# Decoder of twelve sublayers on one core: how the second and third mixture of experts fetch their tokens

## Chip, core and metric

One core of one Trainium2 chip runs the whole program. The metric is the time of one execution in microseconds (us), the median over runs.

## What is computed

A pre-norm decoder over 4 x 256 = 1024 tokens of 128 floats: four groups of self-attention, cross-attention and a feed-forward sublayer, each in the form x = x + f(layernorm(x)). Three of the four feed-forward sublayers are mixtures of experts. This case is about the second and third (L1_ffn and L2_ffn), which send each token to two of eight experts:

```
# L1_ffn: xt is [1024, 128], hidden width 512, silu gate
scores = xt @ gate_w.T
top_vals, top_idx = top_k(scores, 2);  top_w = softmax(top_vals)
h  = silu(einsum('td,ehd->eth', xt, w1)) * einsum('td,ehd->eth', xt, w3)
ye = einsum('eth,edh->etd', h, w2)
y  = einsum('te,etd->td', combine(top_idx, top_w), ye)

# L2_ffn: as above, with relu and biases instead of the gate
probs = softmax(xt @ gate_w.T);  topk_probs, topk_idx = top_k(probs, 2)
hidden  = relu(einsum('th,ehf->tef', xt, w1) + b1)
all_out = einsum('tef,efh->teh', hidden, w2) + b2
y = sum_k all_out[topk_idx] * topk_probs
```

The first mixture (L0_ffn) sends each token to one of 32 experts and has a shared expert beside them.

## The kernel before

Tokens lie on the 128 partitions in eight tiles (NT = 8); x and its normalised form h are [128, 8, 128]. A mixture sorts its tokens by expert into slots, and cuts the slots into blocks of 128 that belong to one expert each. The second and third mixture have 2 x 8 + 7 = 23 blocks, the first 39. Blocks are computed in order, for each: turn the block's tokens on TensorE (turn_tensor, L1774, with a copy back by ScalarE, L1810), multiply by the expert's first matrices (up_tensor, L1788 and L1790), activate (ScalarE L1848 and VectorE L1992 in the second mixture, ScalarE L1842 in the third), multiply by the last matrix (down_tensor, L1801), copy to SBUF (VectorE L1999), and scatter the rows to a scratch in memory (GpSimd, L2045). At the end the scratch is read back by token and added into x (L2021), and the next sublayer begins with its normalisation. All engines have their own queue and meet at semaphores; the order in each queue is written out by hand.

**Routing.** TensorE computes the scores (L1697). VectorE picks the experts, TensorE counts the tokens ahead of each (L1706), and place_vector works out the expert of every block (expert_of, L1905, first increment of `placed`) and the slot of every token (`slotf`, the reductions of L1913). Then map_vector turns that round: which token is in which row of which block (L1943 to L1964, with one product on TensorE, L1716); `mapped` is raised at its first list (token_of, for the gathers) and its second (scatter_to, for the scatters of results).

**How tokens come to a block.** In the first mixture, GpSimd scatters the eight tiles of h to their slots in the scratch scr_x (L2034), SyncE waits for all of them and loads four blocks with one plain transfer (x_sync, L1635); the second such load is issued right behind. In the second and third, SyncE writes h twice to another scratch, scr_h, ahead of the routing (L1651); when `mapped` is raised, GpSimd gathers the rows of the first eight blocks with an indirect transfer each (gather_gpsimd, L2057), and then, behind the scatter of block b, those of block b + 8. The tokens of a block lie in a ring of eight (xin), which is turned in groups: four blocks in the first mixture, two in the others (GB).

**Weights.** SyncE loads the expert's matrices of block after block into five buffers (L1661): 384 KB in the first mixture, 768 in the second, 514 in the third. A buffer is loaded again when the block that used it is done with L1801.

**Other work in the loops.** In the second mixture's loop VectorE and GpSimd also normalise the context for a later sublayer: behind the scatter of block 6 (and its gather) GpSimd raises the variances to a power (L273), and VectorE waits for that.

Of the kernel before, what the change touches and what calls it, by code (L numbers as in the profile page):

```python
# [8 lines left out]
P = 128  # L9
B, S, D = 4, 256, 128  # L10
T = B * S
NT = T // P
# [12 lines left out]
ALU = mybir.AluOpType  # L25
# [54 lines left out]
def program(nc, a, ctx):  # L80

    sb = lambda name, shape, dt=F32: ctx.enter_context(nc.sbuf_tensor(name, shape, dt))
    new = lambda name: ctx.enter_context(nc.semaphore(name))
    counter = lambda name, totals, step=1: Count(new(name), totals, step)
# [3 lines left out]
    h = sb("h", [P, NT, D])  # L88
# [51 lines left out]
    def bank(i, lo=0, hi=512):  # L140
        return ps[:, i, lo:hi]
# [25 lines left out]
    x_done = counter("x_done", [1] * N_SUB)  # L167
# [47 lines left out]
    def made(n):  # L215

        return {6: 8, 7: 6, 8: 7}.get(n, n)

    def parts_of(n):

        return norm_parts[made(n)]

    def tiles_of(n, part):

        count = NT // parts_of(n)
        return slice(part * count, (part + 1) * count)
# [126 lines left out]
    class Attention:  # L353
# [1142 lines left out]
        def gpsimd_step(self, pool, what, s, u):  # L1496
# [14 lines left out]
            if what == "t_var":  # L1511
# [7 lines left out]
            dict(name="L2_ffn", sub=8, experts=8, chunks=4, shared=0, choices=2, gate_at=40)]  # L1519
    blocks = [m["choices"] * NT + m["experts"] - 1 for m in MOES]  # L1520
    RING = 8
    GB = [4, 2, 2]
    groups = [-(-n // gb) for n, gb in zip(blocks, GB)]
    SLOTS = max(blocks) * P
    WS = 5
# [10 lines left out]
    r1 = sb("r1", [P, NT, 32])  # L1536
    r2 = sb("r2", [P, NT, 32])
    rcol = sb("rcol", [P, 8, NT])
    place = sb("place", [P, NT], mybir.dt.int32)
    expert_of = sb("expert_of", [P, 1], mybir.dt.int32)  # L1540

    wslot = [wring[:, 0, :], wring[:, 1, :], wring2[:, 0, :], wring2[:, 1, :], tmp[:, 0:1536]]
# [5 lines left out]
    slotf = tmp[:, 8064:8112].rearrange("p (i k t) -> p i k t", i=3, k=2)  # L1548
# [12 lines left out]
    routed_mm = counter("routed_mm", [1] * 3)  # L1561
    chosen = counter("chosen", [1] * 3)
    ranked_mm = counter("ranked_mm", [1] * 3)
    placed = counter("placed", [2, 1, 1])
    r_exp = counter("r_exp", [1] * 3)
    sorted_out = counter("sorted_out", [NT, 0, 0], 16)
    h_spill = counter("h_spill", [0, 4, 4], 16)
    hot = counter("hot", [m["choices"] for m in MOES])
    map_mm = counter("map_mm", [1] * 3)
    mapped = counter("mapped", [2] * 3)  # L1570
    x_in = [counter(f"x_in{i}", [len(range(i, groups[0], 2)), 0, 0], 16) for i in range(2)]
    x_rows = [counter(f"x_rows{i}", [0] + [sum(min(2, n - 2 * g) for g in range(i, ng, 4)) for n, ng in zip(blocks[1:], groups[1:])],
                      16) for i in range(4)]
    x_tp = counter("x_tp", groups)
    x_T = counter("x_T", groups)
# [22 lines left out]
    class Mixture:  # L1598
        def __init__(self, m, norm):
            c = MOES[m]  # L1600
            self.m, self.norm, self.name, self.sub = m, norm, c["name"], c["sub"]
            self.e, self.c, self.shared, self.gate_at = c["experts"], c["chunks"], c["shared"], c["gate_at"]
            self.choices, self.nb, self.ng, self.sh = c["choices"], blocks[m], groups[m], sh[m]
            self.relu = self.name == "L2_ffn"
            self.width = self.c * P
            self.packed = a[f"{self.name}_w"]
            self.gb, self.held = GB[m], RING // GB[m]
            at = 4608 if self.shared else 5632
            hots = tmp[:, at:at + 512 * self.choices].bitcast(BF16)
            self.row_hot = hots.rearrange("p (i j) -> p i j", j=P)  # L1610
            ids = tmp[:, at + 512 * self.choices:at + 512 * self.choices + NT * self.choices * self.nb].bitcast(BF16)
            self.ids = ids.rearrange("p (i w n) -> p i w n", w=2, n=self.nb)
# [29 lines left out]
        def sync(self, sp):  # L1642
            m, n = self.m, self.packed.shape[2]
            if not self.shared:
                sp.wait_ge(x_done.sem, x_done.at(self.sub - 1, 1))
                parts = parts_of(self.norm)
                border = tiles_of(self.norm, parts - 1).start
                for part, at in ((parts - 1, slice(0, border)), (parts, slice(border, NT))):
                    sp.wait_ge(ln_h.sem, ln_h.at(made(self.norm), part))
                    for k in range(2):  # L1650
                        sp.dma_start(scr_h[1 + k * T:1 + (k + 1) * T, :].rearrange("(t p) d -> p t d", p=P)[:, at, :],  # L1651
                                     h[:, at, :]).then_inc(h_spill.sem, 16)
            if self.relu:
                constant_rows(sp)
            sp.wait_ge(placed.sem, placed.at(m, 1))
            for b in range(self.nb):
                r = b + self.shared
                if r >= WS:
                    sp.wait_ge(down_mm.sem, down_mm.at(m, self.sh // 2 + b - WS + 1))
                expert = sp.value_load(expert_of[b:b + 1, 0:1], min_val=0, max_val=self.e - 1 + self.shared)  # L1660
                sp.dma_start(wslot[r % WS][:, 0:n], self.packed[bass.ds(expert, 1), :, :].rearrange("o p n -> p (o n)")  # L1661
                             ).then_inc(w_in[r % WS].sem, 16)
                if self.choices == 1:
                    if b == 0:
                        sp.wait_ge(sorted_out.sem, sorted_out.at(m, NT))
                        self.x_sync(sp, 0)
                    if b % self.gb == 0 and b // self.gb + 1 < self.ng:
                        self.x_sync(sp, b // self.gb + 1)
            for i in range(4):
                sp.wait_ge(y_spill[i].sem, y_spill[i].at(m, len(range(i, self.nb, 4))))  # L1670
            n = self.choices * NT
            to = backs[:, 0:n, :].rearrange("p (k t) d -> p k t d", t=NT)
            of = scr_y[1:1 + n * P, :].rearrange("(k t p) d -> p k t d", t=NT, p=P)
            for i in range(2):
                at = slice(i * NT // 2, (i + 1) * NT // 2)
                for k in range(self.choices):
                    sp.dma_start(to[:, k, at, :], of[:, k, at, :]).then_inc(gathered[i].sem, 16)
# [84 lines left out]

        def turn_tensor(self, pe, g):
            m, n = self.m, self.group(g)
            if self.choices == 1:
                pe.wait_ge(x_in[g % 2].sem, x_in[g % 2].at(m, g // 2 + 1))
            else:
                pe.wait_ge(x_rows[g % 4].sem, x_rows[g % 4].at(m, sum(self.group(q) for q in range(g % 4, g + 1, 4))))
            if g <= 1:
                pe.wait_ge(mapped.sem, mapped.at(m, 1))  # L1770
            if g:
                pe.wait_ge(x_T.sem, x_T.at(m, g))
            for k in range(n):
                ins = pe.transpose(bank(6 + g % 2, k * P, k * P + P), xin[:, self.at(g * self.gb + k), :], ident[:, :])  # L1774
            ins.then_inc(x_tp.sem, 1)
# [109 lines left out]
        def place_vector(self, dve):  # L1885

            m, e = self.m, self.e
# [23 lines left out]
            for k, choice in enumerate((comb, r2)[:self.choices]):  # L1911
                do(dve.tensor_tensor(r1[:, :, 0:e], L, choice[:, :, 0:e], ALU.mult))
                do(dve.tensor_reduce(slotf[:, 0, k, :], r1[:, :, 0:e], AX.X, ALU.add))  # L1913
            if self.choices == 1:
                dve.tensor_scalar(place[:, :], slotf[:, 0, 0, :], -1.0, None, ALU.add).then_inc(placed.sem, 1)
            else:
                self.map_vector(dve)
            if self.choices == 2:

# [107 lines left out]

        def gpsimd(self, pool):
            m = self.m
            if self.choices == 1:  # L2030
                pool.wait_ge(placed.sem, placed.at(m, 2))
                pool.wait_ge(written, 16 * 7)
                for t in range(NT):
                    pool.indirect_dma_start(scr_x, bass.IndirectOffsetOnAxis(ap=place[:, t:t + 1], axis=0),  # L2034
                                            h[:, t, :], None).then_inc(sorted_out.sem, 16)
                pool.wait_ge(mapped.sem, mapped.at(m, 1))
            else:
                pool.wait_ge(h_spill.sem, h_spill.at(m, 4))
                pool.wait_ge(mapped.sem, mapped.at(m, 1))
                for b in range(RING):  # L2040
                    self.gather_gpsimd(pool, b)
            pool.wait_ge(mapped.sem, mapped.at(m, 2))
            for b in range(self.nb):
                pool.wait_ge(y_sb.sem, y_sb.at(m, b + 1))
                pool.indirect_dma_start(scr_y, bass.IndirectOffsetOnAxis(ap=scatter_to[:, b:b + 1], axis=0),  # L2045
                                        yblk[:, self.at(b), :], None).then_inc(y_spill[b % 4].sem, 16)
                if self.choices == 2 and b + RING < self.nb:
                    self.gather_gpsimd(pool, b + RING)
                if m == 1 and b in (6, 6 + CTX_STEPS):
                    norm_gpsimd(pool, 7 + b // CTX_STEPS)  # L2050
# [1332 lines left out]
```

## Time and profile before

| | before |
|---|---|
| median of three runs | 1408.11 us (1400.82 to 1410.24) |
| the profiled execution's own time | 1408.11 us, span 1406.3 us |
| busy: TensorE, VectorE, ScalarE, GpSimd | 82%, 64%, 50%, 20% of the span |
| chain that ended last, by engine | TensorE 62%, VectorE 14%, DMA 8%, ScalarE 5%, issue 5%, SyncE 3%, GpSimd 3% |
| granted TensorE clock, mean | 0.907 |
| first, second, third mixture | around 217 to 336, 464 to 574 and 1047 to 1146 us of the span |

In the views, PE is TensorE, DVE VectorE, ACT ScalarE, POOL GpSimd and SP SyncE. Tiles have the names of the program's buffers: most of a mixture's tiles lie inside `probs`, two weight buffers inside `wring`. The chain of waits is followed back from the last instruction, so it names at each moment the work that the end waited for. A granted clock of 1.00 is the upper level of TensorE's clock (2.4 GHz); 0.5 is the lower (1.2 GHz).

### The profile page before, as it was taken

The page shows a single profiled execution, that of the slowest core. Times are in us where ns is not written, and L with a number is a line of the kernel's source. Part 1 is how long each engine was busy: PE and PEld are TensorE (multiplying, and loading weights), DVE is VectorE, ACT ScalarE, POOL GpSimd, SP SyncE. Part 2 cuts the span into 40 slices and gives each one's busy share as a digit, 9 for nine tenths or more (in the row PEclk, how much of TensorE's full clock was granted, in tenths as well). Part 3 has the DMA queues.
Part 4 walks back from the last instruction along what each step waited for, and adds up shares of the span by engine and source line. Part 5 has one row for each costly group of instructions (what it writes and reads, how often), then busy time and mean ns, then how long its engine had stood idle before and what let it go on. Part 6 is the DMA issues. An engine that isn't in the chain of part 4 may idle for free.

```text
span 1406.3 us, 26569 instructions
## 1 busy us (share of the span) xinstructions
PE 1156.6 (82%) x9417; PEld 719.1 (51%) x9423; DVE 893.2 (64%) x2330; ACT 707.1 (50%) x1446; POOL 279.6 (20%) x565
## 2 busy tenths in 40 slices
PE   4878997686596399568999999999984867989995
PEld 2334344684243299355666667666664742343333
DVE  5758975335577444786666766676643156777876
ACT  3665883222452022215665666665652525656674
POOL 2522121453010256100000000000003714212220
PEclk9788999898798699789999999999996977999996
DMA  7431243694602477100000000000015825122200
GB/s 177 105 69 44 64 130 124 211 287 146 154 2 97 153 238 241 34 1 1 1 1 1 1 1 1 1 1 1 1 45 172 267 93 132 53 57 58 53 8 15
DMA packets 88035, 114.07 MB, mean 81 GB/s; under 512 B 11089, under 2 KB 68254, under 8 KB 87438
## 3 DMA queue, kind: packets, MB, share of 16 engines
q1 hardware_dynamic: 83458, 103.26, 24.8%
q0 software_dynamic: 4448, 9.12, 2.2%
q8 instruction: 77, 1.26, 0.4%
q14 instruction: 52, 0.43, 0.1%
HBM read 85.53 MB, written 25.82 MB: 79 GB/s over the span
## 4 chain that ended last, share of the span: by engine, by line
PE 62%; DVE 14%; DMA 8%; ACT 5%; issue 5%; SPq 3%; POOL 3%; DVEq 0%; ACTq 0%; POOLq 0%
PE ps L2629 7%; PE ps L2636 7%; PE ps L1168 6%; PE ps L2644 6%; PE ps L918 4%; PE ps L2663 3%; PE ps L2670 3%; PE ps L927 3%; PE ps L1788 3%; PE ps L1080 2%; PE ps L1801 2%; PE ps L1790 2%; DMA wring<-in_L_ffn_w 2%; PE ps L1203 2%; PE ps L968 1%
## 5 line engine op out<-in xcount | busy, mean ns | idle before, releaser
L2778 DVE CUSTOM_DVE_ANT_0 wring<-ps,probs 128x768 f32<-128x768 f32 x128 | 122.5, 957 | 52.6 <-PE ps L2629 52.0
L1168 PE MATMUL ps<-probs,vaug 128*32 128x256 f32 (+1 forms) x1792 | 144.6, 397 | 12.0 <-ACT probs L1132 7.8
L2737 ACT COPY qs<-ps 128x768 f32<-128x768 f32 x128 | 102.3, 800 | 97.8 <-PE ps L2636 97.8
L273 POOL TENSOR_TENSOR rstd<-veps,mhalf 128x4 f32<-128x4 f32 (+2 forms) x28 | 26.5, 948 | 549.7 <-DVE veps L241 514.5
L1123 ACT ACTIVATE probs<-ps 128x512 f32<-128x512 f32 x192 | 104.2, 595 | 62.0 <-PE ps L968 61.7
L1000 DVE TENSOR_REDUCE mx<-ps 128x2 f32<-128x1024 f32 (+1 forms) x96 | 115.6, 1220 | 20.5 <-PE ps L918 19.5
L1127 ACT ACTIVATE probs<-ps 128x512 f32<-128x512 f32 x192 | 104.7, 594 | 40.6 <-PE ps L1080 39.4
L2719 ACT ACTIVATE wring<-wring,r 128x768 f32<-128x768 f32 x128 | 120.8, 944 | 3.3 <-DVE r L2781 3.3
L2636 PE MATMUL ps<-ident,wring 128*128 128x128 f32 x768 | 110.4, 281 | 3.2 <-DVE wring L2821 3.2
L2636 PEld LDWEIGHTS ps<-ident,wring 128*128 128x128 f32 x768 | 84.5, 141 | 39.5 <-issue 35.4
L2629 PE MATMUL ps<-probs 64*128 64x512 f32 (+1 forms) x512 | 99.9, 508 | 1.1 <-DVE r L2778 1.1
L2045 POOL DMA_INDIRECT scr_y<-probs x85 | 82.7, 973 | 78.7 <-DVE probs L1999 71.1
L988 DVE CUSTOM_DVE_ANT_0 wring<-ps,m3x 128x512 f32<-128x512 f32 x128 | 83.2, 688 | 14.3 <-PE ps L918 7.4
L918 PE MATMUL ps<-ks,qs 49*128 49x256 bf16 (+1 forms) x512 | 80.3, 352 | 13.7 <-DMA ks<-scr_first 5.7
L2644 PE MATMUL ps<-qs,ks 128*64 128x256 f32 x768 | 89.9, 383 | 0.0
L1992 DVE TENSOR_TENSOR probs<-gated,ps 128x256 f32<-128x256 f32 (+1 forms) x62 | 32.2, 519 | 90.6 <-ACT gated L1848 47.0
L1788 PE MATMUL ps<-probs,wring 128*128 128x128 f32 x428 | 79.0, 290 | 7.0 <-DMA wring<-in_L_ffn_w 5.0
L2821 DVE TENSOR_SCALAR wring<-wring,r 128x768 f32<-128x768 f32 x128 | 79.5, 621 | 4.5
L1848 ACT ACTIVATE gated<-ps 128x256 f32<-128x256 f32 (+1 forms) x62 | 28.7, 463 | 88.5 <-PE ps L1790 88.5
L1788 PEld LDWEIGHTS ps<-probs,wring 128*128 128x128 f32 x428 | 63.9, 202 | 10.6 <-DMA wring<-in_L_ffn_w 7.5
L2629 PEld LDWEIGHTS ps<-probs 64*128 64x128 f32 x512 | 44.2, 186 | 47.1 <-issue 38.1
L1168 PEld LDWEIGHTS ps<-probs,vaug 128*32 128x32 f32 x1792 | 37.0, 110 | 60.3 <-issue 56.1
(355 smaller groups left out, 2348.8 us busy)
## 6 DMA issues: line engine op xcount, KB each, us to landing
wring<-in_L_ffn_w SPq DMA_DIRECT2D x19, 768.0 KB, 6.1
wring<-in_L_ffn_w SPq DMA_DIRECT2D x32, 384.0 KB, 4.2
wring<-in_L_ffn_w SPq DMA_DIRECT2D x19, 514.0 KB, 5.1
qs<-scr_q SPq DMA_DIRECT2D x18, 192.0 KB
qs<-scr_qx SPq DMA_DIRECT2D x16, 192.0 KB
probs<-in_L_ffn_w SPq DMA_DIRECT2D x8, 384.0 KB
probs<-in_L_ffn_w SPq DMA_DIRECT2D x4, 768.0 KB
scr_k<-probs SPq DMA_DIRECT2D x21, 128.0 KB, 2.4
```

What stands on the lines that cost most here:

```text
L918: ins = pe.matmul(bank(at[r], i * self.keys, (i + 1) * self.keys), self.qv(s, c, r, ROWS_A, t * P, (t + 1) * P), self.kv(s, c, r, ROWS_A), ...
L1000: dve.tensor_reduce(out, src, AX.X, ALU.max, negate=True).then_inc(a_max.sem, 1)
L1123: act.activation(probs[:, s % 2, 2 * c + r, kt0 * S:(kt0 + 2) * S], bank(self.banks(3, k)[r]), ACT.Exp).then_inc(p_exp.sem, 1)
L1127: act.activation(probs[:, s % 2, 2 * c + r, kt0 * S:(kt0 + 2) * S], bank(4 + k % 2), ACT.Exp).then_inc(p_exp.sem, 1)
L1168: ins = pe.matmul(ps[32 * j:32 * j + 32, self.av_bank(s), q0:S], vaug[:, s % 2, kt, j, :], probs[:, s % 2, j, at:at + S - q0], start=(kt = ...
L1788: ins = pe.matmul(bank(k % 2)[:, at], gate[:, at], cols, start=True, stop=True)
L2629: ins = pe.matmul(bank(2 * j + lo // 512, 0, hi - lo), self.qT[rows, g % 2, k * P:(k + 1) * P], self.kT[rows, g % 3, lo:hi], start=True, s ...
L2636: ins = pe.transpose(self.buffer("turn", i, t * P, t * P + P), self.sc[:, i % 4, t * P:(t + 1) * P], ident[:, :])
L2644: ins = pe.matmul(self.buffer("sum", i, 0, S)[HW * j:HW * j + HW, :], self.v[:, i % 3, t, j * HW:(j + 1) * HW], self.pT[:, i % 2, j, t, :] ...
L2719: act.activation(self.sc[:, i % 4, :], self.sc[:, i % 4, :], ACT.Exp, bias=self.neg[:, i % 4:i % 4 + 1], accum_out=self.tot[:, i % 4:i % 4 ...
L2737: act.copy(self.pT[:, g % 2, j, :, k * P:(k + 1) * P], self.buffer("turn", i, 0, KV).rearrange("p (t n) -> p t n", n=P)).then_inc(self.out ...
L2778: dve.tensor_tensor_reduce(self.sc[:, s, :], src, self.maskb[:, u // (2 * PR), :], 1.0, -3.0e38, ALU.add, ALU.max, self.top[:, s:s + 1]).t ...
```

## The change

The second and third mixture fetch their tokens as the first does. When the slots are known, VectorE writes them as integers (`place`, now for both choices, 16 columns), ahead of map_vector. GpSimd scatters the eight tiles of h twice, once for each choice: sixteen indirect transfers to scr_x. SyncE loads the weights of blocks 0 to 3, waits there for all sixteen, loads groups 0 and 1 of four blocks each with a plain transfer, and goes on with the weights; each later group is loaded ahead of its use in the same queue. The gathers and the writes to scr_h are gone, and groups have four blocks in all three mixtures. The first mixture's program stays as it is.

```diff
-    GB = [4, 2, 2]
+    GB = [4, 4, 4]
...
-    place = sb("place", [P, NT], mybir.dt.int32)
+    place = sb("place", [P, 2 * NT], mybir.dt.int32)
...
-    placed = counter("placed", [2, 1, 1])
+    placed = counter("placed", [2] * 3)
-    sorted_out = counter("sorted_out", [NT, 0, 0], 16)
-    h_spill = counter("h_spill", [0, 4, 4], 16)
+    sorted_out = counter("sorted_out", [NT, 2 * NT, 2 * NT], 16)
+    h_spill = counter("h_spill", [0] * 3, 16)
...
+            self.sorted = True
+            self.early = 0 if self.shared else 3
...
             if not self.shared:
+                sp.wait_ge(x_done.sem, x_done.at(self.sub - 1, 1))
+            if not self.sorted:
                 sp.wait_ge(x_done.sem, x_done.at(self.sub - 1, 1))
                 parts = parts_of(self.norm)
...
-                if self.choices == 1:
-                    if b == 0:
-                        sp.wait_ge(sorted_out.sem, sorted_out.at(m, NT))
+                if self.sorted:
+                    if b == self.early:
+                        sp.wait_ge(sorted_out.sem, sorted_out.at(m, self.choices * NT))
                         self.x_sync(sp, 0)
-                    if b % self.gb == 0 and b // self.gb + 1 < self.ng:
+                    if b == self.early or b > self.early and b % self.gb == 0 and b // self.gb + 1 < self.ng:
                         self.x_sync(sp, b // self.gb + 1)
...
-            if self.choices == 1:
+            if self.sorted:
                 pe.wait_ge(x_in[g % 2].sem, x_in[g % 2].at(m, g // 2 + 1))
...
-            if self.choices == 1:
-                dve.tensor_scalar(place[:, :], slotf[:, 0, 0, :], -1.0, None, ALU.add).then_inc(placed.sem, 1)
-            else:
+            if self.sorted:
+                dve.tensor_scalar(place[:, 0:self.choices * NT], slotf[:, 0, 0:self.choices, :].rearrange("p k t -> p (k t)"),
+                                  -1.0, None, ALU.add).then_inc(placed.sem, 1)
+            if self.choices == 2:
                 self.map_vector(dve)
...
-            if self.choices == 1:
+            if self.sorted:
                 pool.wait_ge(placed.sem, placed.at(m, 2))
                 pool.wait_ge(written, 16 * 7)
-                for t in range(NT):
+                for t in range(self.choices * NT):
                     pool.indirect_dma_start(scr_x, bass.IndirectOffsetOnAxis(ap=place[:, t:t + 1], axis=0),
-                                            h[:, t, :], None).then_inc(sorted_out.sem, 16)
+                                            h[:, t % NT, :], None).then_inc(sorted_out.sem, 16)
...
-                if self.choices == 2 and b + RING < self.nb:
+                if not self.sorted and b + RING < self.nb:
                     self.gather_gpsimd(pool, b + RING)
```

## Rows read from the trace of the kernel before

**Rows 1.** Chain of waits, second mixture's start: start us, us, engine, tile, line
```profile
477.24 0.23 DVE probs L1913
...
479.64 2.37 DVE probs L1951 x2
...
483.50 0.19 DVE probs L1964
...
490.53 0.70 PE ps L1774 x2
...
491.77 0.77 PE ps L1788 x2
```

**Rows 2.** Timeline of GpSimd, second mixture: start, us, line, operation [idle before <-releaser]
```profile
483.82 1.06 POOL L2057 DMA_INDIRECT probs<-scr_h,probs  x1 [20.34 <-DVE probs L1964]
...
492.68 0.94 POOL L2057 DMA_INDIRECT probs<-scr_h,probs  x1 [0.30 <-issue]
...
518.52 1.68 POOL L273 TENSOR_TENSOR rstd<-veps,mhalf 128x8 f32<-128x8 f32 x1
```

**Rows 3.** Chain of waits, third mixture's start
```profile
1061.60 0.23 DVE probs L1913
...
1074.65 0.70 PE ps L1774 x2
```

**Rows 4.** Windows: busy us (instructions) of each engine, granted clock, DMA share, GB/s
```profile
491.00:496.00 5.00, 4.45 (x24) 4.26 (x23) 0.00 (x0) 2.09 (x3) 2.02 (x3) 0.55 0.23 46
...
496.00:560.00 64.00, 61.54 (x547) 60.97 (x546) 30.77 (x95) 17.18 (x34) 38.71 (x38) 1.00 0.77 259
...
1080.00:1131.00 51.00, 43.22 (x370) 41.31 (x369) 7.97 (x26) 28.30 (x98) 36.17 (x37) 1.00 0.76 234
```

**Rows 5.** Timeline of GpSimd, third mixture's loop
```profile
1083.11 0.97 POOL L2057 DMA_INDIRECT probs<-scr_h,probs  x1 [0.31 <-issue]
...
1119.04 0.97 POOL L2057 DMA_INDIRECT probs<-scr_h,probs  x1 [0.30 <-issue]
```

**Rows 6.** Timeline of TensorE, third mixture's loop
```profile
1080.46 1.06 PE L1788 MATMUL ps<-probs,wring 128*128 128x128 f32 x8
...
1084.25 1.06 PE L1788 MATMUL ps<-probs 128*128 128x128 f32 x8
...
1127.17 1.06 PE L1788 MATMUL ps<-probs,wring 128*128 128x128 f32 x8
```

**Rows 7.** Chain of waits, first mixture's start
```profile
239.66 0.18 DVE place L1915
...
240.79 1.22 POOL scr_x L2034
...
250.51 2.24 DMA scr_x<-h,place
...
255.42 1.11 PE ps L1774 x4
...
257.25 0.77 PE ps L1788 x2
```

**Rows 8.** Chain of waits, a late weight load in the first mixture
```profile
303.23 0.46 PE ps L1801 x4
...
309.61 0.49 PE ps L1788 x2
```

**Rows 9.** DMA: loads, KB, median us to landing; first, second, third mixture's loop
```profile
wring<-in_L_ffn_w SPq DMA_DIRECT2D x27, 384.0 KB, 4.3
...
probs<-scr_x SPq DMA_DIRECT2D x6, 256.0 KB, 5.6
...
DMA packets 3536, 15.90 MB, mean 300 GB/s; under 512 B 783, under 2 KB 783, under 8 KB 3532
...
wring<-in_L_ffn_w SPq DMA_DIRECT2D x12, 514.0 KB, 4.9
```

**Rows 10.** Timeline of TensorE, second mixture's loop
```profile
521.50 1.16 PE L1801 MATMUL ps<-wring,probs 128*128 128x128 f32 x8 [1.58 <-DVE probs L1992]
```

More of the change, by code:

```diff
@@ L1570, in program @@
     mapped = counter("mapped", [2] * 3)
-    x_in = [counter(f"x_in{i}", [len(range(i, groups[0], 2)), 0, 0], 16) for i in range(2)]
-    x_rows = [counter(f"x_rows{i}", [0] + [sum(min(2, n - 2 * g) for g in range(i, ng, 4)) for n, ng in zip(blocks[1:], groups[1:])],
+    x_in = [counter(f"x_in{i}", [len(range(i, n, 2)) for n in groups], 16) for i in range(2)]
+    x_rows = [counter(f"x_rows{i}", [0] * 3,
                       16) for i in range(4)]
```

## Prediction, made before the changed kernel was run

> **What bounds the kernel now.** I began with the chain of work that ended last, on the page: it runs mostly along TensorE, so a change counts where TensorE waits for something else. The diff touches the second and third mixture only, so I read those two next, each as two stretches: the wait ahead of the first block, and the loop over its 23 blocks.
>
> Ahead of the loop the chain reads the same way in both mixtures. In the second, VectorE has the slot of every token at 477.47 (end of L1913), then spends six more microseconds on turning slots into a list of tokens per block, up to L1964 at 483.69 [rows 1]. GpSimd issues the first gather 0.13 us later, at 483.82, released by L1964 [rows 2], and TensorE turns the first group of blocks at 490.53 [rows 1]. In the third the slots are there at 1061.83 and the turn is at 1074.65 [rows 3]. No other work of weight is left to do in that wait, so each microsecond of it is one of the program.
>
> In the loops two different things set the pace. In the windows, TensorE is busy 61.54 of 64 us in the second mixture's loop, but only 43.22 of 51 in the third's, both at the full granted clock [rows 4]. The third is paced by GpSimd: from the first gather inside the loop to the last, 1083.11 to 1119.04, there are 14 steps of one scatter of results and one gather, so 2.57 us a block, half of it the gather's [rows 5]. Where TensorE is not held up it needs (1084.25 - 1080.46) / 2 = 1.90 us a block; over the whole loop, from the third block's first product at 1080.46 to the last block's at 1127.17, it gets 46.71 / 20 = 2.34 [rows 6].
>
> **The change, part by part.**
>
> *Sixteen scatters in front (the cost).* A token now has to be written to memory, confirmed, and read back before TensorE may start; before, its row was written long before its slot was known. The first mixture already works this way, and its chain is the price list: the place of the tokens is ready at 239.84, the first scatter starts 0.95 us later, the last of its eight starts at 250.51, and TensorE turns the first loaded group at 255.42, 4.91 us after that [rows 7]. What the other two need is sixteen.
>
> The step between two issues: eight gathers in a row took (492.68 - 483.82) / 7 = 1.27 us each [rows 2]; the first mixture's eight scatters took (250.51 - 240.79) / 7 = 1.39, since some lasted longer, such as its first with 1.22 us [rows 7] against a gather's 0.94. Fifteen steps are therefore 19.0 to 20.8 us. VectorE is at work beside the long ones; the second mixture has two operations of L1951, 2.37 us together [rows 1], that now lie beside the first scatters. So I add some 0.8 us to 15 x 1.27 and take 19.85, between the two.
>
> By the Trainium skill's SBUF — State Buffer, "Who interferes with whom", a VectorE instruction with two SBUF inputs contends with a GpSimd instruction that reads SBUF, and the later of the two blocks until the earlier is done. If the two of L1951 held issue for all their length, the fifteen steps would be 19.0 + 2.4 = 21.4 us, and the two mixtures together some 3 us later than I forecast. The first mixture's long scatter was only some 0.3 us longer than a gather, so the trace shows a part of that rule's price.
>
> The delay of the first scatter: 0.95 us in the first mixture, 0.13 for the gather here. I take 0.95, as it is the same instruction behind the same wait. The new VectorE operation for the place is 0.18 us [rows 7], with its gap 0.2.
>
> Second mixture: 477.47 + 0.2 + 0.95 + 19.85 + 4.91 = 503.4, where TensorE turned its first group at 490.53: +12.8 us (ends: 501.6 and 504.4, so +11.1 and +13.8). Third: 1061.83 + 0.2 + 0.95 + 19.85 + 4.91 = 1087.7 against 1074.65: +13.1 (ends +11.4 and +14.0).
>
> *Four blocks a group.* The first group is now four transposes and one copy of 512 columns. From the first turn to the first product that is 257.25 - 255.42 = 1.83 us in the first mixture [rows 7] against 491.77 - 490.53 = 1.24 for two [rows 1]: +0.6 in each. Inside the loops the transposes are as many as before.
>
> *Twenty-three gathers removed in each (the gain).* In the third mixture GpSimd then has one scatter a block, half of today's step, and stops setting the pace. Next comes TensorE with 1.90, or the weights. Of these five buffers exist; one is refilled when its block is done and is needed three blocks on. In the first mixture that took 5.92 us from the end of a block (303.69) to the product that waited (309.61), which allows one block in 1.97 us with loads of 384 KB [rows 8]. That is one such case, where the load was late. A 514 KB load of the third mixture lands in 4.9 us (median), 0.6 more than the first mixture's 4.3 [rows 9], so a late one allows (5.92 + 0.6) / 3 = 2.17, and one on time leaves TensorE's 1.90. In the second mixture's loop the same queues carried 300 GB/s without holding TensorE up [rows 9]; a block of 657 kB (526 of weights, 66 in, 66 out) in 2.05 us is 320. I take 2.05, about the middle, and keep 1.90 and today's 2.34 as ends. Twenty steps: 41.0 us instead of 46.7, so -5.7 (ends -8.8 and 0).
>
> In the second mixture TensorE sets the pace, so the gathers were hidden, but for one place: GpSimd's power for the next sublayer's normalisation stands behind a scatter and a gather, VectorE waits for it, and TensorE stands 1.58 us until 521.50 [rows 2, 10]. Without that gather's 1.27 it loses 0.3: -1.3 (ends -1.6 and 0).
>
> *What I cost at nothing.* The four writes of the tokens to the other scratch go away; they are issued ahead of the routing, and the first gather was released by L1964, not by them [rows 2]. SyncE now waits for the scatters with four weight loads issued and the fifth, and the loads of groups 0 and 1, behind that wait. In the third mixture the scatters are in near 1085; the fifth load then lands near 1091 (some 1 us of issue, 4.9 of landing [rows 9]), and block 4, whose product is at 1084.25 today [rows 6], is due near 1098. In the second it lands near 509 (I scale 4.9 by 768 / 514), and four blocks of 61.54 / 23 = 2.7 us keep TensorE busy until about 516. If that cover were gone, TensorE would lose one landing of 5 to 7 us. The later loads of four blocks are issued six blocks or more ahead. VectorE's place operation pushes its list of tokens back by 0.2 us; the list is now ready some 19 us before the first block is. The clock after the longer wait: it is low at the start of a loop today too (0.55 granted over the first 5 us, so mostly the lower of its two levels, 1.2 GHz [rows 4]), and I take that stretch as unchanged; were it 3 us longer, 1.5 us in each mixture would be lost at half speed, which I leave to the high end.
>
> *The sum.* Second mixture: +12.8 + 0.6 - 1.3 = +12.1. Third: +13.1 + 0.6 - 5.7 = +8.0. Together +20.1 us, with ends of 10.1 + 3.2 = +13.3 and 14.4 + 14.6 = +29.0, and +32 with the clock. Each mixture's end leads straight to the next sublayer, so nothing takes this up. The profiled execution took 1408.11 us (span 1406.3), which is also the median of the three runs shown; the forecast is **1428 us**.
>
> **Rivals.**
>
> *Weights bound the third loop.* If the loads at a higher pace land so late that the loop stays at 2.34, the gain of 5.7 is gone: 1434 us. For it: the first mixture's loop, with smaller loads, is held up by them. Against: the second's carried 300 GB/s with larger ones.
>
> *Everything at its cheap end.* Steps of 1.27 with no slowing, a first scatter after 0.13 us, and a third loop at 1.90: and the whole stall gone: +13.3, so 1421 us, which is within 1%. For it: the undisturbed issues keep 1.27 exactly.
>
> *Scatters that cost little to issue (faster).* If GpSimd could hand over sixteen scatters in the time of one, as a queue that accepts work at once would, the first group would be there at 483.5 and 1067.9, both earlier than today: 7.0 and 6.8 us. With the other terms the sum is -7.7 - 11.9 = -19.6, so 1388 us. It decides where the step falls under about 0.6 us: 20.1 / 30 = 0.67 less than 1.27. Against it stand all rows of GpSimd's indirect transfers, none of which takes under 0.94 us [rows 2, 5, 7]. The Trainium skill's DMA: Bandwidth & Descriptors, "Anatomy of one DMA — SWDGE (gpsimd) path", would have it so: dispatch about 50 ns, and many descriptors before generating them costs noticeably; the rows here do not bear that out.
>
> *The change doesn't do what it says:* the loads of four blocks arrive late in the loop, in place of the gathers. Such a load lands in 5.6 us [rows 9]; at each of the third mixture's five later groups that would be 28 us, so 1456. Against: it is issued six blocks, over 11 us, ahead of its use.
>
> **How the numbers follow.** Forecast 0.71, weights 0.11, cheap end 0.12, faster 0.03, late loads 0.03. About 1%, 14 us, is what a measurement of this kernel can tell from no change (the three runs span 1400.8 to 1410.2). The slower cases hold 0.85, less 0.03 for the forecast's own edge under 1422: slower 0.82; within 1% 0.12 + 0.03 = 0.15; faster 0.03. The range, 1418 to 1438, takes in both ends of the sum up to part of the clock's term, and leaves out the faster case and late loads.
>
> **What would show it.** Right: in the second and third mixture sixteen scatters of scr_x with a step near 1.3 us; the first turn 25 to 26 us behind the slots instead of 13; a third loop near 2.05 us a block with TensorE waiting for weights or nothing; a second loop with TensorE as busy as today and the stall behind the power cut to some 0.3. Wrong: a step well under 1.2 us, a wait of VectorE's list or the fifth weights ahead of the first blocks, or a third loop that stays at 2.3.

## The result, and the profile after

The changed kernel takes 1428.05 us (median of 10 runs, 1424.81 to 1435.73) against 1409.35 for the kernel before, beside it on the same chip (10 runs, 1400.82 to 1412.68). The ratio is 1.0146, with a 95% interval of 1.0122 to 1.0169: slower, by 18.7 us. The forecast was 1428. The profiled execution of the changed kernel took 1431.24 us, with a span of 1429.5; it is 23.2 us longer than the span of before.

To see where the time went I read both traces by stage, with three clocks in each of the two mixtures. The first is the end of the second reduction that gives the slots (L1913 before, L1917 after); the second is TensorE's first turn of a group; the third is the start of the last scatter of results, where the loop is over. The slots, on VectorE's timeline of the changed kernel (start us, us, engine, line, operation, out<-in, count), second mixture and then third:

```profile
475.75 0.22 DVE L1917 TENSOR_REDUCE probs<-r 128x8 f32<-128x64 f32 x1
476.00 0.17 DVE L1919 TENSOR_SCALAR place<-probs 128x16 int32<-128x16 f32 x1
...
478.28 2.36 DVE L1956 TENSOR_TENSOR probs<-probs,expert_order 128x1024 bf16<-128x1024 f32 x2
...
1073.59 0.22 DVE L1917 TENSOR_REDUCE probs<-r 128x8 f32<-128x64 f32 x1
```

The sixteen scatters, on GpSimd's timeline (in brackets the idle time ahead of an instruction, and what ended it), the second mixture's first three and its last, the power, the last scatter of results; then the third's first and last, and its first two and last of results:

```profile
476.94 1.24 POOL L2039 DMA_INDIRECT scr_x<-h,place  x1 [14.86 <-issue]
478.48 1.85 POOL L2039 DMA_INDIRECT scr_x<-h,place  x1 [0.30 <-issue]
480.64 0.96 POOL L2039 DMA_INDIRECT scr_x<-h,place  x1 [0.30 <-issue]
...
497.09 0.96 POOL L2039 DMA_INDIRECT scr_x<-h,place  x1 [0.30 <-issue]
...
529.51 1.68 POOL L273 TENSOR_TENSOR rstd<-veps,mhalf 128x8 f32<-128x8 f32 x1
...
572.45 0.96 POOL L2050 DMA_INDIRECT scr_y<-probs  x1 [0.38 <-DVE probs L2004]
...
1074.77 1.24 POOL L2039 DMA_INDIRECT scr_x<-h,place  x1 [13.97 <-issue]
...
1094.92 0.96 POOL L2039 DMA_INDIRECT scr_x<-h,place  x1 [0.30 <-issue]
1107.57 0.96 POOL L2050 DMA_INDIRECT scr_y<-probs  x1 [11.69 <-DVE probs L2004]
1109.22 0.96 POOL L2050 DMA_INDIRECT scr_y<-probs  x1 [0.69 <-DVE probs L2004]
...
1151.36 0.96 POOL L2050 DMA_INDIRECT scr_y<-probs  x1 [0.54 <-DVE probs L2004]
```

Behind the last of the sixteen, the chain of waits of the changed kernel (start us, us, what), at the start of the second and of the third loop:

```profile
497.09 2.23 DMA scr_x<-h,place
499.34 2.75 DMA probs<-scr_x
502.13 1.13 PE ps L1778 x4
...
504.01 0.77 PE ps L1792 x2
...
1094.92 2.23 DMA scr_x<-h,place
1097.16 2.77 DMA probs<-scr_x
1099.97 1.13 PE ps L1778 x4
...
1101.86 3.65 PE ps L1792 x16
```

The reader is to see that nothing but GpSimd's sixteen issues, one write, one load and one turn lies between the slots and the first product. The first turn stands 502.13 - 475.97 = 26.16 us behind the slots, where it stood 13.06 behind them [rows 1]; in the third it is 1099.97 - 1073.81 = 26.16 against 12.82 [rows 3]. (The table below is read on the timelines alone, where the slots of the kernel before end 0.01 us earlier.)

The loops, in the windows of the changed kernel (us; busy us and instructions of PE, PEld, DVE, ACT, POOL; granted clock, DMA share, GB/s):

```profile
504.00:509.00 5.00, 4.99 (x28) 5.00 (x29) 0.50 (x1) 1.76 (x2) 0.00 (x0) 0.61 0.38 127
...
509.00:573.00 64.00, 61.62 (x546) 60.85 (x544) 30.78 (x96) 15.96 (x27) 25.13 (x25) 1.00 0.76 256
...
1106.40:1151.00 44.60, 42.87 (x363) 41.03 (x361) 7.90 (x26) 27.12 (x91) 21.13 (x22) 1.00 0.82 261
```

and on TensorE's timeline, with the stall behind the power in the second mixture, and the third block's, some later and the last block's first products in the third:

```profile
532.48 1.16 PE L1805 MATMUL ps<-wring,probs 128*128 128x128 f32 x8 [0.48 <-DVE probs L1997]
...
1106.67 1.06 PE L1792 MATMUL ps<-probs,wring 128*128 128x128 f32 x8
...
1112.03 1.06 PE L1792 MATMUL ps<-probs,wring 128*128 128x128 f32 x8
...
1118.51 1.16 PE L1792 MATMUL ps<-probs,wring 128*128 128x128 f32 x8 [0.15 <-DMA wring<-in_L_ffn_w]
...
1120.69 1.16 PE L1792 MATMUL ps<-probs 128*128 128x128 f32 x8
...
1127.17 1.16 PE L1792 MATMUL ps<-probs,wring 128*128 128x128 f32 x8 [0.41 <-DMA wring<-in_L_ffn_w]
...
1147.20 1.16 PE L1792 MATMUL ps<-probs,wring 128*128 128x128 f32 x8 [0.19 <-DMA wring<-in_L_ffn_w]
```

The second loop is as full as before; the stall behind the power fell from 1.58 us [rows 10] to 0.48. In the third, TensorE's busy time went from 43.22 of 51 us [rows 4] to 42.87 of 44.6. Twenty blocks take 1147.20 - 1106.67 = 40.53 us instead of 46.71 [rows 6], 2.03 a block instead of 2.34. That mean is made of two paces: (1112.03 - 1106.67) / 3 = 1.79 us a block while the weights are there, and 1120.69 - 1118.51 = 2.18 where they come late (no turn lies in either stretch).

Who waits for whom has turned round there. In the kernel before, TensorE waited for gathered tokens, by its waits from 1080 to 1131 (us in total, times, longest):

```profile
PE ps L1774 <- DMA probs<-scr_h,probs: 6.6, 7, 1.9
```

In the changed kernel, by its waits from 1105 to 1151, GpSimd waits for results, and TensorE's loads of weights into its array (PEld) wait for the DMA of weights:

```profile
POOL scr_y L2050 <- DVE probs L2004: 30.6, 20, 11.7
...
PEld ps L1792 <- DMA wring<-in_L_ffn_w: 2.0, 5, 0.6
```

The kernel before reached its last scatters of results here, by GpSimd's timeline:

```profile
561.61 0.97 POOL L2045 DMA_INDIRECT scr_y<-probs  x1 [0.37 <-DVE probs L1999]
...
1131.22 0.97 POOL L2045 DMA_INDIRECT scr_y<-probs  x1 [0.53 <-DVE probs L1999]
```

From the slots to the last scatter is 572.45 - 475.97 = 96.48 us against 84.15 in the second mixture, 12.33 more, and 1151.36 - 1073.81 = 77.55 against 69.40 in the third, 8.15 more. That is 20.5 of the 23.2 us between the two spans. The other 2.7 lie outside the two mixtures and are the difference of two single executions; I attribute them to nothing. The medians differ by 18.7.

### The profile page after: what moved, and what is told of

Read it like the earlier page. It is cut to its first block, busy times and chain, and to the rows that moved or that the text cites. A ratio compares the mean times of both kernels' runs of the same rounds, so it can differ in the third digit from the quotient of the medians.

```text
span 1429.5 us, 26528 instructions
## 1 busy us (share of the span) xinstructions
PE 1163.5 (81%) x9417; PEld 719.6 (50%) x9423; DVE 893.4 (63%) x2332; ACT 706.1 (49%) x1434; POOL 268.2 (19%) x551
## 3 DMA queue, kind: packets, MB, share of 16 engines
q8 instruction: 77, 1.26, 0.4%
## 4 chain that ended last, share of the span: by engine, by line
PE 46%; DVE 8%; issue 5%; DMA 3%; POOL 3%; ACT 3%; SPq 1%; DVEq 0%; ACTq 0%; POOLq 0%
PE ps L2634 7%; PE ps L2641 7%; PE ps L2649 6%; PE ps L2668 3%; PE ps L2675 3%; PE ps L927 3%; PE ps L1792 2%; PE ps L1168 2%; POOL scr_x L2039 2%; PE ps L1805 2%; PE ps L918 2%; PE ps L968 1%; ACT probs L1123 1%; PE ps L1794 1%; PE ps L2682 1%
```

## Experiments

The theory: each scatter in front costs GpSimd one issue of 1.26 us (0.96 busy and 0.30 to the next), TensorE has nothing to do meanwhile, and the time paid is the number of issues by that. The rivals: groups of four are the price, as TensorE waits for four blocks where it waited for two; or something that doesn't grow with the number of scatters, such as the trip through memory; or, for the part given back, another bound of the third loop than the weights. All stages of the experiments, read as above (us behind the slots, each from one profiled execution, on the timelines):

| kernel | 2nd: first turn | 2nd: last result scatter | 3rd: first turn | 3rd: last result scatter |
|---|---|---|---|---|
| before | 13.07 | 84.15 | 12.83 | 69.40 |
| after | 26.16 | 96.48 | 26.16 | 77.55 |
| e1, second mixture only | 25.96 | 97.39 | 11.74 | 69.02 |
| e2, third mixture only | 13.33 | 85.47 | 26.15 | 77.97 |
| e3, eight scatters | 16.01 | 87.32 | 15.98 | 67.04 |
| e4, gathers, groups of four | 13.70 | 113.26 | 12.66 | 95.71 |
| e5, scatters awaited earlier | 25.96 | 95.81 | 26.02 | 79.17 |
| e6, loads of two | 25.47 | 96.05 | 25.48 | 78.94 |
| e7, twelve gathers ahead | 12.96 | 83.72 | 12.24 | 66.64 |
| e8, e7 with late weights | 10.54 | 80.97 | 10.93 | 66.37 |
| e9, half the third's weights | 25.98 | 98.29 | 26.11 | 74.27 |

**One mixture at a time.** e1 makes the change in the second mixture alone, e2 in the third alone; the other one keeps its gathers and groups of two.

```diff
-    GB = [4, 4, 4]
-            self.sorted = True
+    GB = [4, 4, 2]                              # e2: [4, 2, 4]
+    SORTED = [True, True, False]                # e2: [True, False, True]
+            self.sorted = SORTED[m]
```

> Only the second mixture scatters its tokens in front; the third keeps the gathers and groups of two. Theory (the price is the issue of sixteen scatters ahead of the first block; what comes back is what the gathers cost in that loop): start of the second mixture +13 us, loop -1.4, so some +12 us on the kernel before, a ratio near 1.0085 (1.006 to 1.011). Rival A (the two mixtures cost about the same, since the third loop gains nothing of its own): half of the whole change, 1.0073, and the third mixture alone the same. Rival B (the groups of four cause the loss): as A.

> Only the third mixture scatters its tokens in front; the second keeps the gathers and groups of two. Theory: start of the third mixture +13 to +13.7 us, its loop from 2.34 to about 2.02 us a block, -6, so +7 to +8 us: a ratio near 1.0055 (1.003 to 1.008), clearly less than the second mixture alone. Rival A: 1.0073, equal to the second alone.

Measured: e1 1.0075 (1.0047 to 1.0103), e2 1.0054 (1.0035 to 1.0073). The order is the one expected, but the intervals overlap, so the times alone don't separate the two. By the stages the second mixture costs 13.2 us alone (97.39 - 84.15) and the third 8.6 (77.97 - 69.40), and each leaves the other where it was within 1.4 us. The two shares add up to the whole as far as the intervals can tell: 0.75 and 0.54% make 1.29, beside 1.46 measured.

**Half the scatters.** e3 scatters the first choice's eight tiles only, so the rows of the second choice are missing from the blocks; all loads and products stay, and SyncE waits for those eight.

```diff
-                for t in range(self.choices * NT):
+                for t in range(NT):
```

> Both mixtures as changed, but only the first choice's eight tiles are scattered and waited for; the rows of the second choice are left out, so those slots hold old rows. Everything behind is as before. Theory: 8 x 1.27 = 10.1 us less in front of each mixture, so 20 us less than the changed kernel: a ratio to the kernel before of about 1.000 (0.997 to 1.003). Rival C (the price is the way through memory, one write and one read, whatever the number of scatters): unchanged, 1.0146. Rival B (groups of four): unchanged, 1.0146.

Measured: 1.001 (0.9993 to 1.0027), 1408.78 us: the whole loss is gone. GpSimd's timeline of e3, first and last of its eight scatters in the second mixture:

```profile
476.14 1.25 POOL L2040 DMA_INDIRECT scr_x<-h,place  x1 [14.21 <-issue]
...
486.16 0.96 POOL L2040 DMA_INDIRECT scr_x<-h,place  x1 [0.30 <-issue]
```

The turn comes 10.15 us earlier than in the changed kernel (26.16 - 16.01): eight issues of 1.27 us. The trip through memory and the groups of four are still there, and at the last result scatter the second mixture is 3.2 us later than in the kernel before, the third 2.4 earlier. So the loss goes with the number of scatters, and neither of the two rivals explains it. Half the scatters are also half the bytes, but the bytes aren't what TensorE waits for: in e3 the turn comes 491.18 - 486.16 = 5.02 us behind the last scatter, in the changed kernel 5.04.

**The groups of four, alone.** e4 is the other half: gathers as before, groups of four in place of two.

```diff
-    GB = [4, 2, 2]
+    GB = [4, 4, 4]
```

> Gathers as in the kernel before, in both mixtures, but turned in groups of four blocks. Theory: the first turn waits for four gathers instead of two (2 x 1.27) and copies 512 columns (+0.6), so +3 us in front of each mixture, and the third loop, paced by GpSimd either way, loses up to 3 us more: a ratio of 1.004 to 1.006. Rival B (the group size causes the loss of the change): 1.0146.

Measured: 1.0373 (1.0349 to 1.0397), 1460.98 us. Both theories missed this, mine by some 45 us. The start is as expected (13.70 and 12.66 in the table); the loss is in the loop, as TensorE's timeline of the third mixture in e4 shows, for the turns of its third to fifth group:

```profile
1123.12 1.12 PE L1779 MATMUL ps<-ident,probs 128*128 128x128 f32 x4 [6.54 <-DMA probs<-scr_h,probs]
...
1139.69 1.12 PE L1779 MATMUL ps<-ident,probs 128*128 128x128 f32 x4 [6.46 <-DMA probs<-scr_h,probs]
...
1155.99 1.11 PE L1779 MATMUL ps<-ident,probs 128*128 128x128 f32 x4 [5.96 <-DMA probs<-scr_h,probs]
```

and the waits of e4, the second mixture's stretch and the third's:

```profile
PE ps L1779 <- DMA probs<-scr_h,probs: 28.3, 5, 8.6
...
PE ps L1779 <- DMA probs<-scr_h,probs: 32.0, 5, 7.6
```

The gathers run eight blocks ahead, so the gather of a group's last block stands behind the result scatter of the block eight earlier, while the group is turned in the middle of the group before it: block 11's gather (blocks counted from 0) is issued after the scatter of block 3 (at 1119.19 in this trace), and TensorE wants it ahead of block 6. In groups of two that same gather stands behind the same scatter, but its group (blocks 10 and 11) is turned ahead of block 9.

The first of the five waits in each line is the one ahead of the loop; the other four make 24.4 us in the third loop, where the kernel before waited 6.6. That is 17.8 of the 25.8 us by which the loop from the first product to the last result scatter is longer. The rest fits TensorE's clock, though no run shows it by itself: the engine stood idle for 6.54 us before 1123.12, and then the granted clock is 0.50, the lower level, up to 1127.50, where eight products take 1.91 us instead of 1.06. Four such stretches, of 3 to 6 us by the granted clock, lose some 9 us at half speed (an estimate), about what is left of the 25.8.

So e4 doesn't measure what a group of four costs by itself, only what it costs where tokens are fetched that late; in the changed kernel a group is one plain load, issued six blocks or more ahead, and TensorE never waits for one after the first. That the groups of four are cheap there rests on e3 and on e6, below.

**When SyncE waits.** In the change SyncE queues four weight loads of the mixture, then waits for the scatters. e5 makes it wait behind the first, so that four loads stand behind the wait.

```diff
-            self.early = 0 if self.shared else 3
+            self.early = 0
```

> As changed, but SyncE waits for the scatters with the weights of one block issued instead of four. Theory (the weights need not be ahead, as TensorE starts slowly and the loads then run at about 2.2 us a block): 0 to 3 us more in each mixture, a ratio to the kernel before of 1.0146 to 1.019. Rival (the prediction's price for lost cover, one landing of 5 to 7 us in each mixture): 1.022 to 1.025.

Measured: 1.0166 (1.0135 to 1.0196), not separable from the change, and below the 1.022 of the rival. In the second mixture nothing is lost; in the third the last scatter is 1.6 us later in this one execution. The prediction's "one landing of 5 to 7 us" for a lost cover was too much. In e5's third mixture the loads of the next three blocks are issued from 1095.09 on, beside the loads of the tokens; the first product starts at 1097.97, and the first product that is shown waiting for weights starts at 1114.74. So the landing of the tokens, the turn and the first block's work cover most of the landing of the weights, and what remains is spread over the loop (TensorE's products wait 2.4 us for weights, in five pieces, against 0.9 in the changed kernel).

**Smaller loads.** e6 loads groups of two blocks in the second and third mixture, with twice as many loads; behind the wait for the scatters SyncE loads three pairs, where the change has two fours (one execution, so no interval).

```diff
-    GB = [4, 4, 4]
+    GB = [4, 2, 2]
```

> As changed, but the plain loads bring two blocks each and groups are turned two at a time. Theory: from the first turn to the first product 1.24 us instead of 1.88 in both mixtures, the wait ahead of the turn and the loops as in the changed kernel, some 1.3 us less in all. Rival B (groups of four cost as much as they did beside the gathers): both loops shorter by tens of us.

Measured: 1426.46 us, one execution. From turn to first product it is 1.24 us again instead of 1.88, and the turn is 0.7 earlier, so the +0.6 of a group of four is real; in the third mixture the last scatter is 1.4 us later all the same, where those 0.64 and 0.7 should have made it 1.3 earlier. One execution can't tell 1 us, so whether pairs are better stays open. Groups of four were not where the 18.7 us went.

**What bounds the third loop now.** e9 loads only the first half of the columns of each expert's weights in the third mixture, and computes with what stands in the other half.

```diff
-                sp.dma_start(wslot[r % WS][:, 0:n], self.packed[bass.ds(expert, 1), :, :] ...
+                part = n // 2 if self.relu else n
+                sp.dma_start(wslot[r % WS][:, 0:part], self.packed[bass.ds(expert, 1), :, 0:part] ...
```

> As changed, but each weight load of the third mixture brings only the first half of the expert's columns (257 KB instead of 514); the other half of the buffer keeps old values. Theory (after the change the third loop stands between TensorE's pace and late weight loads): no wait for weights left, 1.90 us a block from the third block's first product to the last block's, so some 2.4 us less over twenty steps. Rival F (the loads of four blocks or the scatters of results still hold it): 2.02 as in the changed kernel.

Measured: 1423.68 us, one execution, beside 1409.2 for the kernel before. On TensorE's timeline of e9, the third block's and the last block's first products:

```profile
1103.05 1.06 PE L1794 MATMUL ps<-probs,wring 128*128 128x128 f32 x8
...
1140.42 1.06 PE L1794 MATMUL ps<-probs,wring 128*128 128x128 f32 x8
```

37.37 / 20 = 1.87 us a block, and no wait for weights is left. That is TensorE's own pace (the prediction read 1.90 from one undisturbed stretch); the weights hold the changed kernel's third loop at 2.03. Another bound of that loop falls.

**The gain without the cost.** If the gathers' price in the third loop is that GpSimd alternates them with result scatters, it may help to fetch further ahead and scatter no tokens. e7 is the kernel before with a ring of twelve gathered blocks instead of eight, and GpSimd's power moved ahead of the gather beside it.

```diff
-                for b in range(RING):
+                for b in range(AHEAD):          # AHEAD = 12
                     self.gather_gpsimd(pool, b)
...
-                if self.choices == 2 and b + RING < self.nb:
-                    self.gather_gpsimd(pool, b + RING)
                 if m == 1 and b in (6, 6 + CTX_STEPS):
                     norm_gpsimd(pool, 7 + b // CTX_STEPS)
+                if not self.sorted and b + AHEAD < self.nb:
+                    self.gather_gpsimd(pool, b + AHEAD)
```

> The kernel before, with gathers and groups of two, but twelve blocks of tokens are gathered ahead instead of eight, and in the loop GpSimd raises the variances to a power ahead of the gather instead of behind it. Theory (the third loop is paced by GpSimd's issues, and only by them): the third loop from 2.34 to about 2.05 us a block, so 5 us, and 1.3 us in the second: a ratio to the kernel before of 0.9955 (0.993 to 0.998). Rival D (weights hold that loop at 2.3 anyway): 0.999 to 1.000.

Measured: 0.9972 (0.9954 to 0.9990), 1403.18 us. It is faster than the kernel before, but by 0.3% only. The third loop, on TensorE's timeline of e7:

```profile
1078.70 1.06 PE L1801 MATMUL ps<-probs,wring 128*128 128x128 f32 x8
...
1122.16 1.16 PE L1801 MATMUL ps<-probs,wring 128*128 128x128 f32 x8
```

43.46 / 20 = 2.17 us a block, where 2.05 was expected. The waits of e7 in that loop name a new one:

```profile
DVE probs L2013 <- DMA scr_y<-probs: 23.0, 10, 2.9
```

VectorE waits for result rows to be scattered, as the ring of eight results is full, and GpSimd is behind with them: it still has 46 indirect transfers to issue, 45 steps x 1.27 = 57.2 us from the first to the last, and it takes 60.3 from its first gather (1066.02) to its last scatter (1126.31). TensorE's products with the last matrix (L1814) wait for VectorE in turn, 3.0 us in five pieces. Fetching further ahead moves gathers out of the loop but not off GpSimd.

**Weights after the first tokens.** The landing of the first gathers looked long in the kernel before: eight gathers share the queues with the preloaded weights. e8 is e7 with SyncE holding the fourth and later weight loads back until the first group has landed.

```diff
+                if not self.sorted and b == 3:
+                    sp.wait_ge(x_rows[0].sem, x_rows[0].at(m, self.gb))
```

> As the one with twelve ahead, and SyncE loads the weights of blocks 3 and 4 only when the first group of tokens has landed. Theory (the first gathers land in 5.1 to 5.3 us instead of 2.5 because five weight loads are on the same queues): 2 to 2.7 us less ahead of each loop, a ratio to the kernel before of 0.992 (0.989 to 0.996). Rival E (the landing is the gather's own): as with twelve ahead, or worse by late weights.

Measured: 0.9965 (0.9948 to 0.9982), 1403.59 us, the same as e7; the 0.992 expected did not come. The earlier landing is there: the issue of the first group's second gather on GpSimd's timeline of e8, second mixture and third,

```profile
484.23 0.96 POOL L2074 DMA_INDIRECT probs<-scr_h,probs  x1 [0.30 <-issue]
...
1066.89 0.95 POOL L2074 DMA_INDIRECT probs<-scr_h,probs  x1 [0.30 <-issue]
```

and TensorE's turn behind it,

```profile
487.05 0.69 PE L1789 MATMUL ps<-ident,probs 128*128 128x128 f32 x2 [5.46 <-DMA probs<-scr_h,probs]
...
1070.12 0.69 PE L1789 MATMUL ps<-ident,probs 128*128 128x128 f32 x2 [5.86 <-DMA probs<-scr_h,probs]
```

are 2.82 and 3.23 us apart. In e7 the third mixture's are 4.53 apart (1067.38 and 1071.91), the second's 5.23:

```profile
482.58 0.95 POOL L2072 DMA_INDIRECT probs<-scr_h,probs  x1 [0.30 <-issue]
...
487.81 0.69 PE L1787 MATMUL ps<-ident,probs 128*128 128x128 f32 x2 [7.86 <-DMA probs<-scr_h,probs]
```

In the second mixture, where TensorE sets the pace, the 2.4 us that the turn gains are still there at the last scatter (80.97 against 83.72). In the third it is given back (66.37 against 66.64), since GpSimd's 46 issues set the end there, however early TensorE starts: from the first gather to the last scatter they take 60.0 us in e8 and 60.3 in e7. The gain of the second mixture doesn't show in the medians either (1403.59 against 1403.18); each interval is some 2.5 us wide on either side, so what e8 is worth stays open.

## Why the prediction was right, step by step, and where it wasn't

- **The number itself** is closer than the working can be. The forecast was 20.1 us on top of 1408.11; the medians differ by 18.7 on top of 1409.35. That 1428 and 1428.05 meet is luck. What bears the prediction out is the stages, 20.5 us in one execution each, and e3, where the loss goes with half the scatters.
- **The delay of the first scatter** was taken from the first mixture as 0.95 us; it is 476.94 - 476.17 = 0.77.
- **The fifteen steps** were to take 19.85 us, with 0.8 us of slowing beside VectorE. They take 497.09 - 476.94 = 20.15, and the same in the third mixture (1094.92 - 1074.77). The undisturbed step is 1.26 us; the first two scatters last 1.24 and 1.85 us instead of 0.96. That is 1.17 us more, so of that term the step's 1.27 was exact and the slowing was a third of a microsecond too small. The Trainium skill's SBUF — State Buffer, "Who interferes with whom", has a VectorE instruction with two SBUF inputs contend with a GpSimd instruction that reads SBUF. This trace agrees in part: the long scatters lie beside VectorE's tensor operations, but beside the pair of L1956, 2.36 us, the second scatter is 0.89 longer only. The term of 21.4 us, which takes the whole pair as held, is 1.25 us too long, about as far off as the cheap end is on the other side (19.05). The first of the pair alone, 1.23 us, still had 1.03 to run when the scatter began, so a hold by that one would fit about as well as a partial one; no run separates the two.
- **From the last scatter to the turn** 4.91 us were read from the first mixture; 5.04 and 5.05 came (2.23 to be confirmed, 2.75 to be loaded, and the gaps).
- **Groups of four** were to cost 0.6 us from turn to product; 1.88 us against 1.24 is that.
- **The second loop** was to lose 1.3 us with the shorter stall behind the power. From first product to last result scatter it is 572.45 - 504.01 = 68.44 us against 561.61 - 491.77 = 69.84: 1.40 less. The stall named lost 1.10 of it, 0.48 being left where 0.3 was forecast; with two smaller ones of its kind, TensorE's waits for VectorE ahead of its products with the last matrix fell from 2.5 to 1.2 us. The length of the loop alone couldn't show that: the same second loop took 69.54 us in e1 and 70.43 in e9, and that of the kernel before 70.90 in e2.
- **The third loop** was to run at 2.05 us a block, about the middle between what late weights and TensorE allow: 2.03. Over twenty blocks that is 6.2 us given back, not 5.7. Both paces came out, 1.87 (e9) for the 1.90 of the prediction and 2.18 for its 2.17, and e9 shows that weights are what makes the slower one. But how many blocks would be late was not worked out: the middle was a choice, and that the mean lies there is luck.
- **The sums** were +12.1 and +8.0 us; by the stages they are +12.3 and +8.2.
- **What was costed at nothing** was at nothing in the trace: no row of TensorE waits for weights anywhere in the second loop, nor in the third before 1115, and VectorE's list is done long before the first block. But the price put on the loss of the weights' cover was wrong: 5 to 7 us were named, and e5, which takes that cover, loses none in the second mixture and 1.6 in the third. The step took a whole landing as lost, where the tokens' own landing, the turn and the first block's work cover most of it.
- **The clock** after the longer wait stays as low as it was: in the 5 us from the second loop's first product on, 0.61 is granted against 0.62 before (the 0.55 of [rows 4] is of a window that starts 0.77 us ahead of the first product). So nothing of the high end was needed.

Of the rivals, late weights do hold part of the third loop's blocks, but the mean is 2.03 and not 2.34. Scatters that cost little to issue are refuted for these transfers by e3: eight of them fewer moved the turn by 10.15 us. The Trainium skill's DMA: Bandwidth & Descriptors has the sequencer's dispatch at about 50 ns in its "Anatomy of one DMA — SWDGE (gpsimd) path"; the whole step from one issue to the next, of which that can be a part at most, is 1.26 us in this trace. That loads come late in the loop is refuted for the plain loads, and e4 shows how dear it is where it does happen.

## What to carry to other kernels

An indirect transfer on GpSimd costs its issue, here 1.26 us each and strictly one after the other (all of them move 128 rows of 512 bytes; what fewer or shorter rows would cost, no run shows). Count how many stand ahead of the first use and how many beside other work, because moving them from a loop that hides them to a start that hides nothing costs their number times that step, however much better the transfers behind them look. Where gathers do set a loop's pace, look at GpSimd's whole count of issues for that stage: fetching further ahead moves them but takes none away. And before a group is made larger, ask how long before its turn the last of its tokens is fetched.

## What the runs showed that I had not expected

- An undisturbed indirect issue costs the same whatever it does: gather or scatter, tokens or results, 0.94 to 1.00 us and 0.30 to the next.
- Larger groups under unchanged gathers cost 52 us in two loops of 23 blocks (e4), with waits of 6.5 us at most in either loop, and TensorE's clock at its lower level again behind them.
- Two gathers land in 2.8 to 3.2 us instead of 5.2 and 4.5 where two weight loads are kept back (e8), so a preload that is not yet needed may delay the transfer that is.
- SyncE may wait for tokens with one weight load queued instead of four, at a cost that the time doesn't show (e5).
